# One transformer stack, software-pipelined over 256 groups: the same steps in another order on every engine

### What does this kernel compute?

```
# layer 0: windowed attention (7x7 windows, shifted by 3, 8 heads), then an MLP
y = LN1(x); q, k, v = windows(y) @ qkv_w.T + qkv_b
a = softmax(q*scale @ k.T + position_bias + mask)        # per window and head, 49 x 49
x = x + (a @ v) @ proj_w.T + proj_b
h = LN3(gelu(LN2(x) @ fc1_w.T + fc1_b)); x = x + h @ fc2_w.T + fc2_b
# layer 1: linear attention over the whole image (16 heads of 4 channels)
u = LN(t); q, k, v = u @ W_qkv.T + b
kv = sum over the image of LN(k).T @ LN(v) / 3136
t = t + gelu((q @ kv + u) @ W_proj.T + b_proj) + u
# layer 2: mixture of 8 experts (64 -> 256 -> 64), top 2 by softmax, on LN(t)
y_e = gelu(xn_e @ W1_e + b1_e) @ W2_e + b2_e
t = t + w_1 * y_(e1) + w_2 * y_(e2)
```

### Which lines change?

The lists of all five engines are another arrangement of the same steps. The offsets differ too (the load runs at +4 and the store at -12, before +5 and -10), and `HANDOVER` is rewritten, because the step that used a bank before another is now a different one. No operation, shape, buffer or transfer is different.

```diff
 ORDER = dict(
-    pe="""o1:+1 pT2:+1 fc2:+0 pT3:+1 in5:-9 o2:+1 gT:-9 in6:-9 o3:+1 in7:-9 out0:-9 in8:-9 oT:+1 uT:+0 s0:+2 in9:-9
-          kv:+0 v:+2 s1:+2 onT:+1 in10:-9 in11:-9 out1:-9 in12:-9 G:+0 xnT:-8 in13:-9 proj:+1 mixp0:+0 in14:-9
-          logit:-8 zT:+3 in15:-9 mixp1:+0 in0:-8 mixp2:+0 out2:-9 mixp3:+0 in1:-8 lp:-7 k:+3 z2T:+1 out3:-9 in2:-8
-          q:+3 fc10:+1 in3:-8 fc11:+1 pT0:+2 comb:-9 hT0:+1 pT1:+2 o0:+2 hT1:+1 in4:-8""",
-    dve="""mvx:-8 st30:+0 st31:+0 mv3:+0 st1:+4 fin:-10 oh:-9 z:+3 t:+0 stu:+0 mvu:+0 u:+0 rc:+1 xn:-8 on:+1 sb0:+2
-           mx0:+2 sb1:+2 kvss:+0 mx1:+2 yg0:-9 kvr:+0 kvn:+0 xl:-8 yg1:-9 Gs:+0 sb2:+2 mixd0:+0 x1:+1 st2:+1 lg0:-8
-           mv2:+1 mixd1:+0 mixd2:+0 mx2:+2 sb3:+2 lg1:-8 mixd3:+0 z2:+1 yg2:-9 mx3:+2 keA:+3 lg2:-8 mv1:+4 yg3:-9
-           top:-8 tw:-8 ve:+2 t2:-7 stx:-7""",
-    act="""hnt0:+0 hnt1:+0 h3:-9 pt2:+1 tanh:-9 h4:-9 pt3:+1 h5:-9 gtt:-9 h6:-9 h7:-9 os:+1 uts:+0 h8:-9 xh:-8 h9:-9
-           sq:+0 sd:+0 h10:-9 ot:+1 h11:-9 h12:-9 xs:-8 h13:-9 h14:-9 h15:-9 zt:+3 h0:-8 h1:-8 lpg:-7 kt:+3 z2t:+1
-           exp:+2 qs:+3 ge0:+1 pt0:+2 ge1:+1 h2:-8 pt1:+2""",
-    pool="""r1:+3 tu:-1 rx:-8 pw1:+3 pwx:-8 r3:+0 v0:-8 v1:-8 pw3:+0 v2:-8 ohp:-9 gate:-9 ru:+0 pwu:+0 v3:-8 v4:-8
-            keB:+2 kse:+0 ya0:-9 sub0:+2 x1b:+1 r2:+1 pw2:+1 sub1:+2 sub2:+2 sub3:+2 ya1:-9 ya2:-9""",
-    sp="""gw:-9 sto:-10 gr0:-9 gr1:-9 ld:+5""",
+    pe="""out2:-10 in0:-9 hT0:+0 hT1:+0 in1:-9 out3:-10 pT0:+1 fc2:+0 pT1:+1 o0:+1 q:+2 pT2:+1 o1:+1 in2:-9 gT:-9
+          o2:+1 pT3:+1 in3:-9 comb:-10 o3:+1 in4:-9 uT:+0 in5:-9 oT:+1 kv:+0 s0:+2 onT:+1 out0:-9 in6:-9 in7:-9
+          proj:+1 v:+2 xnT:-8 in8:-9 G:+0 logit:-8 in9:-9 in10:-9 mixp0:+0 s1:+2 mixp1:+0 in11:-9 zT:+3 in12:-9
+          mixp2:+0 out1:-9 mixp3:+0 z2T:+1 in13:-9 lp:-7 in14:-9 k:+3 fc10:+1 in15:-9 fc11:+1""",
+    dve="""mx1:+1 ve:+1 yg1:-10 mx2:+1 t2:-8 mx3:+1 st30:+0 stx:-8 st31:+0 lg2:-9 yg2:-10 mvx:-8 mv3:+0 top:-9 tw:-9
+           st1:+4 oh:-9 yg3:-10 t:+0 stu:+0 keA:+2 mv1:+4 mvu:+0 u:+0 z:+3 xn:-8 rc:+1 on:+1 fin:-10 kvss:+0 sb0:+2
+           sb1:+2 kvr:+0 xl:-8 kvn:+0 x1:+1 st2:+1 mv2:+1 Gs:+0 lg0:-8 yg0:-9 mixd0:+0 mx0:+2 mixd1:+0 sb2:+2 lg1:-8
+           z2:+1 mixd2:+0 sb3:+2 mixd3:+0""",
+    act="""h14:-10 ge0:+0 h15:-10 ge1:+0 exp:+1 hnt0:+0 hnt1:+0 kt:+2 pt0:+1 tanh:-9 pt1:+1 h0:-9 pt2:+1 qs:+2 h1:-9
+           h2:-9 pt3:+1 h3:-9 gtt:-9 os:+1 uts:+0 h4:-9 h5:-9 sq:+0 sd:+0 ot:+1 xh:-8 h6:-9 h7:-9 xs:-8 h8:-9 h9:-9
+           h10:-9 zt:+3 h11:-9 h12:-9 z2t:+1 lpg:-7 h13:-9""",
+    pool="""sub1:+1 ya0:-10 sub2:+1 sub3:+1 r3:+0 rx:-8 pw3:+0 pwx:-8 v0:-8 ohp:-9 ya1:-10 gate:-9 ya2:-10 v1:-8 ru:+0
+            pwu:+0 v2:-8 v3:-8 v4:-8 tu:+0 r1:+4 kse:+0 pw1:+4 keB:+2 x1b:+1 r2:+1 pw2:+1 sub0:+2""",
+    sp="""ld:+4 sto:-12 gw:-9 gr0:-9 gr1:-9""",
 )
 HANDOVER = dict(
...
-    uT="hnT_ready:0:1 hid_ready:0:1 q_ready:2:0 z2T_ready:0:0 zT_ready:2:0 x1_ready:0:0 g_ready:-1:0"
-         " oT_ready:0:0 uT_ready:-1:0",
+    uT="q_ready:2:0 hnT_ready:0:1 hid_ready:0:1 z2T_ready:0:0 zT_ready:2:0 g_ready:-1:0 x1_ready:0:0"
+         " oT_ready:0:0 uT_ready:-1:0",
...
 )
```

More of the change, by code:

```diff
@@ L90 @@
+    sp="""ld:+4 sto:-12 gw:-9 gr0:-9 gr1:-9""",
 )
 HANDOVER = dict(
+    out2="yg_ready:0:1 yg_ready:0:0 y_ready:-1:0 yg_ready:-1:3 yg_ready:-1:2",
+    out3="yg_ready:0:2 yg_ready:0:1 yg_ready:0:0 y_ready:-1:0 yg_ready:-1:3",
+    comb="yg_ready:0:3 yg_ready:0:2 yg_ready:0:1 yg_ready:0:0 y_ready:-1:0",
+    out0="y_ready:-1:0 yg_ready:-1:3 yg_ready:-1:2 yg_ready:-1:1 yg_ready:-1:0",
+    out1="yg_ready:0:0 y_ready:-1:0 yg_ready:-1:3 yg_ready:-1:2 yg_ready:-1:1",
+    hT0="hid_ready:0:0 gelu_ready:-8:0 mix:-1:3 mix:-1:2 mix:-1:1 mix:-1:0 logit_kept:-9:0 xs_ready:-9:0"
+         " kv_ready:-1:0 gateT_ready:-10:0 t_ready:-1:0 hnT_ready:-1:0",
@@ new lines @@
+    fc2="hnT_ready:0:0 hid_ready:0:0 gelu_ready:-8:0 mix:-1:3 mix:-1:2 mix:-1:1 mix:-1:0 logit_kept:-9:0"
+         " xs_ready:-9:0 kv_ready:-1:0 gateT_ready:-10:0 t_ready:-1:0",
+    gT="t_ready:9:0 hnT_ready:9:0 hid_ready:9:0 gelu_ready:1:0 mix:8:3 mix:8:2 mix:8:1 mix:8:0"
+         " logit_kept:0:0 xs_ready:0:0 kv_ready:8:0 gateT_ready:-1:0",
+    kv="gateT_ready:-9:0 t_ready:0:0 hnT_ready:0:0 hid_ready:0:0 gelu_ready:-8:0 mix:-1:3 mix:-1:2 mix:-1:1"
+         " mix:-1:0 logit_kept:-9:0 xs_ready:-9:0 kv_ready:-1:0",
@@ new lines @@
+    xnT="kv_ready:8:0 gateT_ready:-1:0 t_ready:8:0 hnT_ready:8:0 hid_ready:8:0 gelu_ready:0:0 mix:7:3 mix:7:2"
+         " mix:7:1 mix:7:0 logit_kept:-1:0 xs_ready:-1:0",
+    logit="xs_ready:0:0 kv_ready:8:0 gateT_ready:-1:0 t_ready:8:0 hnT_ready:8:0 hid_ready:8:0 gelu_ready:0:0"
+         " mix:7:3 mix:7:2 mix:7:1 mix:7:0 logit_kept:-1:0",
+    mixp0="logit_kept:-8:0 xs_ready:-8:0 kv_ready:0:0 gateT_ready:-9:0 t_ready:0:0 hnT_ready:0:0 hid_ready:0:0"
+         " gelu_ready:-8:0 mix:-1:3 mix:-1:2 mix:-1:1 mix:-1:0",
@@ new lines @@
+    mixp1="mix:0:0 logit_kept:-8:0 xs_ready:-8:0 kv_ready:0:0 gateT_ready:-9:0 t_ready:0:0 hnT_ready:0:0"
+         " hid_ready:0:0 gelu_ready:-8:0 mix:-1:3 mix:-1:2 mix:-1:1",
+    mixp2="mix:0:1 mix:0:0 logit_kept:-8:0 xs_ready:-8:0 kv_ready:0:0 gateT_ready:-9:0 t_ready:0:0"
+         " hnT_ready:0:0 hid_ready:0:0 gelu_ready:-8:0 mix:-1:3 mix:-1:2",
+    mixp3="mix:0:2 mix:0:1 mix:0:0 logit_kept:-8:0 xs_ready:-8:0 kv_ready:0:0 gateT_ready:-9:0 t_ready:0:0"
+         " hnT_ready:0:0 hid_ready:0:0 gelu_ready:-8:0 mix:-1:3",
@@ new lines @@
+    lp="mix:7:3 mix:7:2 mix:7:1 mix:7:0 logit_kept:-1:0 xs_ready:-1:0 kv_ready:7:0 gateT_ready:-2:0"
+         " t_ready:7:0 hnT_ready:7:0 hid_ready:7:0 gelu_ready:-1:0",
+    fc10="gelu_ready:-8:0 mix:-1:3 mix:-1:2 mix:-1:1 mix:-1:0 logit_kept:-9:0 xs_ready:-9:0 kv_ready:-1:0"
+         " gateT_ready:-10:0 t_ready:-1:0 hnT_ready:-1:0 hid_ready:-1:0",
+    hT1="hid_ready:0:1 z2T_ready:0:0 zT_ready:2:0 g_ready:-1:0 x1_ready:0:0 oT_ready:0:0 uT_ready:-1:0"
+         " q_ready:1:0 hnT_ready:-1:1",
@@ new lines @@
+    q="hnT_ready:-2:1 hid_ready:-2:1 z2T_ready:-2:0 zT_ready:0:0 g_ready:-3:0 x1_ready:-2:0 oT_ready:-2:0"
+         " uT_ready:-3:0 q_ready:-1:0",
+    uT="q_ready:2:0 hnT_ready:0:1 hid_ready:0:1 z2T_ready:0:0 zT_ready:2:0 g_ready:-1:0 x1_ready:0:0"
+         " oT_ready:0:0 uT_ready:-1:0",
+    onT="uT_ready:-1:0 q_ready:1:0 hnT_ready:-1:1 hid_ready:-1:1 z2T_ready:-1:0 zT_ready:1:0 g_ready:-2:0"
+         " x1_ready:-1:0 oT_ready:-1:0",
+    proj="oT_ready:0:0 uT_ready:-1:0 q_ready:1:0 hnT_ready:-1:1 hid_ready:-1:1 z2T_ready:-1:0 zT_ready:1:0"
+         " g_ready:-2:0 x1_ready:-1:0",
@@ new lines @@
+    G="x1_ready:1:0 oT_ready:1:0 uT_ready:0:0 q_ready:2:0 hnT_ready:0:1 hid_ready:0:1 z2T_ready:0:0"
+         " zT_ready:2:0 g_ready:-1:0",
+    zT="g_ready:-3:0 x1_ready:-2:0 oT_ready:-2:0 uT_ready:-3:0 q_ready:-1:0 hnT_ready:-3:1 hid_ready:-3:1"
+         " z2T_ready:-3:0 zT_ready:-1:0",
+    z2T="zT_ready:2:0 g_ready:-1:0 x1_ready:0:0 oT_ready:0:0 uT_ready:-1:0 q_ready:1:0 hnT_ready:-1:1"
+         " hid_ready:-1:1 z2T_ready:-1:0",
+    fc11="z2T_ready:0:0 zT_ready:2:0 g_ready:-1:0 x1_ready:0:0 oT_ready:0:0 uT_ready:-1:0 q_ready:1:0"
+         " hnT_ready:-1:1 hid_ready:-1:1",
@@ L94 @@
+    pT0="vexp_ready:0:0 o_ready:-1:0 pT_ready:-1:3 pT_ready:-1:2 pT_ready:-1:1 pT_ready:-1:0",
+    pT1="pT_ready:0:0 vexp_ready:0:0 o_ready:-1:0 pT_ready:-1:3 pT_ready:-1:2 pT_ready:-1:1",
     pT2="pT_ready:0:1 pT_ready:0:0 vexp_ready:0:0 o_ready:-1:0 pT_ready:-1:3 pT_ready:-1:2",
@@ L97 @@
     v="o_ready:-1:0 pT_ready:-1:3 pT_ready:-1:2 pT_ready:-1:1 pT_ready:-1:0 vexp_ready:-1:0",
[L98 to L127, removed]
@@ L128 @@
-    comb="yg_ready:0:3 yg_ready:0:2 yg_ready:0:1 yg_ready:0:0 y_ready:-1:0",
-    uT="hnT_ready:0:1 hid_ready:0:1 q_ready:2:0 z2T_ready:0:0 zT_ready:2:0 x1_ready:0:0 g_ready:-1:0"
-         " oT_ready:0:0 uT_ready:-1:0",
[L131 to L146, removed]
+    o0="kT_ready:1:0 score_bias:0:3 score_bias:0:1 o_kept:-1:0",
     s0="score_bias:-1:2 score_bias:-1:0 | o_kept:-1:0 kT_ready:0:0 score_bias:-1:3 score_bias:-1:1",
@@ L149 @@
     k="score_bias:-1:3 score_bias:-1:1 o_kept:-2:0 kT_ready:-1:0",
-    o0="kT_ready:1:0 score_bias:0:3 score_bias:0:1 o_kept:-1:0",
 )
```

### What does the profiler show before the change?

The page is one execution under the profiler, slowest core; times in us unless marked ns, Lnnn a source line. Parts: engine busy times, 40 slices in busy tenths (PEclk is TensorE's granted clock), DMA queues, the critical chain, the costliest instruction groups (busy, mean ns, idle before and its releaser), DMA issues. The chain is left out here.

```text
span 8551.3 us, 254939 instructions
## 1 busy us (share of the span) xinstructions
PE 7998.7 (94%) x77810; PEld 5197.8 (61%) x77810; DVE 6646.8 (78%) x26070; ACT 6253.5 (73%) x10999; POOL 4618.5 (54%) x7940
## 2 busy tenths in 40 slices
PE   6799999999999999999999999999999999999987
PEld 5566666666666666666666666666666666666652
DVE  4467788878887888878888888888888788788762
ACT  2367777777777777777777777777777777777764
POOL 1245555555555555555555555555555555555542
PEclk9999999999999999999999999999999999999998
DMA  0001111111111111111111111111111111111111
GB/s 23 4 25 30 35 31 35 35 35 35 31 35 35 35 35 32 35 35 35 31 35 35 35 32 35 35 35 33 33 36 35 34 32 35 36 35 31 35 28 40
DMA packets 216035, 281.52 MB, mean 33 GB/s; under 512 B 30372, under 2 KB 214217, under 8 KB 214345
## 3 DMA queue, kind: packets, MB, share of 16 engines
q1 hardware_dynamic: 214600, 264.20, 10.9%
HBM read 235.04 MB, written 28.90 MB: 31 GB/s over the span
## 5 line engine op out<-in xcount | busy, mean ns | idle before, releaser
L1281 ACT ACTIVATE ht<-ps,be 128x392 f32<-128x392 f32 x4096 | 2346.6, 586 | 561.3 <-PE ps L697 344.4
L707 PE MATMUL ps<-ht,we 128*64 128x392 f32 x8192 | 1587.7, 509 | 17.9 <-DVE yg L1035 17.6
L697 PE MATMUL ps<-xs,we_hi 128*128 128x392 f16 x4096 | 1384.3, 338 | 97.4 <-ACT ht L1281 96.1
L697 PE MATMUL ps<-xs,we_lo 128*128 128x392 f16 x4096 | 1358.7, 332 | 0.0
L1088 POOL TENSOR_TENSOR sc<-sc,mx 113x392 f32<-113x392 f32 x1024 | 916.4, 905 | 429.1 <-DVE mx L872 429.1
L697 PEld LDWEIGHTS ps<-xs,we_hi 128*128 128x128 f16 x4096 | 407.2, 99 | 880.7 <-issue 535.4
L707 PEld LDWEIGHTS ps<-ht,we 128*64 128x64 f32 x8192 | 501.7, 137 | 698.8 <-issue 617.2
L1105 POOL TENSOR_TENSOR kvsd<-kvsd,cs 98x128 f32<-98x128 f32 x256 | 102.5, 400 | 1328.9 <-ACT kvsd L1247 1328.9
L1074 POOL TENSOR_TENSOR rs<-ve,cs 98x4 f32<-98x4 f32 x768 | 790.7, 1030 | 21.4
L1174 ACT ACTIVATE pt<-ps 98x392 f32<-98x392 f32 x1024 | 513.6, 502 | 320.6 <-PE ps L557 302.2
L1035 DVE SCALAR_TENSOR_TENSOR yg<-ps,be,gb 128x392 f32<-128x392 f32 x1024 | 625.3, 611 | 121.7 <-DMA gb<-gates 63.8
(11 more groups left out here) (185 smaller groups left out, 19025.9 us busy)
## 6 DMA issues: line engine op xcount, KB each, us to landing
gb<-gates SPq DMA_DIRECT2D x1024, 196.0 KB, 3.7
xg<-in_x SPq DMA_DIRECT2D x256, 98.0 KB
out_y<-yo SPq DMA_DIRECT2D x256, 98.0 KB
gates<-gtt SPq DMA_DIRECT2D x256, 12.2 KB
bias<-in_rel SPq DMA_DIRECT2D x1, 1200.5 KB
bias<-in_w SPq DMA_DIRECT2D x2, 512.0 KB
gb<-in_amask SPq DMA_DIRECT2D x2, 300.1 KB
we<-in_w SPq DMA_DIRECT2D x1, 512.0 KB
```

The source lines that it names most:

```text
L697: last = pe.matmul(pH[b % 2][:, 0:GTOK], we1[half][:, 128 * b:128 * (b + 1)], xs[:, g.j % 2, :], start=(half == 0), stop=(half == 1))
L707: last = pe.matmul(pY[C * e:C * (e + 1), 0:GTOK], we2[:, b, :], ht[:, b % 8, :], start=(h == 0), stop=(h == 1), skip_group_check=True)
L1281: act.activation(ht[:, b % 8, :], pH[b % 2][:, 0:GTOK], ACT.Gelu, bias=be1[:, b:b + 1], scale=1.0 / WSCALE).then_inc(S["h_ready"], 1)
```

### What were the times without the change?

| | before |
|---|---|
| time, median of 3 | 8549.95 us (8541.93 to 8550.66) |
| profiled execution | 8553.12 us, span 8551.3 us |
| PE busy over the span | 7998.7 us (94%), 77810 matmuls |
| DVE / ACT / POOL busy | 6646.8 (78%) / 6253.5 (73%) / 4618.5 (54%) |
| 4000 to 5000 us: PE / DVE / ACT / POOL busy | 955.78 / 817.69 / 774.32 / 573.17 us |
| granted clock, mean | 0.984 |
| DMA | 281.52 MB, mean 33 GB/s |

### What did the forecast say?

TensorE was taken to bound the steady part. New waits before uT and proj, perhaps at logit, less 0.6 us of old waits, were netted to about +1.0 us in each of 256 groups, +250 us: 8800 us, range 8630 to 8900.

### Faster or slower?

Faster: a run takes 3.2% less time than it did.

The kernel with the new order takes 8267.67 us (median, 8261.15 to 8274.04), the one before 8545.94 us in the same comparison: ratio 0.9681, 95% interval 0.9669 to 0.9694. It is 3.2% faster; 8800 us, slower, was forecast.

What follows compares the result with a forecast made beforehand.

Steps and rivals of the forecast that it cites:

- TensorE bounds the steady part, and what decides is which waits it meets.: Steady groups: TensorE busy 955.8 of 1000 us, work unchanged at 29.8 to 30.0 us per group, so only its waits matter.
- The old order adds about 0.6 us of waits.: TensorE, old order: about 0.6 us waits per group, 0.35 behind the table load before the expert GELU; all gone in new order.
- A wait of about 1.0 before uT: From fc2 to uT: keA and mv1 lengthen VectorE's chain to about 7.8 us against 6.8 of TensorE steps; wait about 1.0.
- proj waits 0.6 to 0.8: Proj can start 4.8 us after kv, TensorE has only 4.2 us of steps; wait 0.6 to 0.8 us.
- The further 0.2 us at logit: TensorE at logit: a further wait of 0.2 us may arise in the new order.
- Net about +1.0 us in each of 256 groups.: Whole kernel: new waits less the old order's 0.6 us give about +1.0 us per group, +250 us.
- The other side in the prediction: Strongest case for faster: VectorE has missed slack, about 0.3 us less per group, 8470 us; faster by over 0.2% got 0.12.
- removal of the wait and neighbouring expert inputs: TensorE: losing the wait behind the table load before the expert GELU, with expert inputs adjacent, leaves about 0.3 us less per group.
- the two new waits: TensorE's waits before uT and proj; the faster case required them to come to under 0.3 us together.

### Why was the prediction wrong?

**Main cause of the outcome.** The kernel became 3.2% faster for two reasons that isolated edits of the old order reproduce. First, VectorE's normalization z2 no longer runs beside GpSimd's softmax subtractions: 303 ns per instruction instead of 529, four of them per group. In the old order z2 lies on one chain, from the attention's projection on TensorE over x1, variance, power, z2, maximum, subtraction, exponential and qs to the second half of fc1 on TensorE, which waits on it. With two subtractions moved out of its way on GpSimd, and nothing else, the old order took 8421.3 us instead of 8540.5, and the ordinary time per group inside the hardware loop fell from 31.01 to 30.48 us; the new order has 30.52. Second, in the unrolled groups before and after the loop the old order puts the table load of the exponential (1.28 us) on that chain, and TensorE waits about 1.0 us per group for it before fc1, with stretches at half clock behind the gap. The new order has the exponential behind both GELU halves of the MLP and qs far behind it, so fc1 waits for neither. With the load made early in those groups as well, the gap fell to 0.16 us and the old order took 8338.1 us instead of 8547.7. The last 75 us between the profiled executions lie at the edge of the loop (39), behind the last group's square root (20) and in the first 32 groups (16); they were not isolated. Nor was the first cause put back into the new order. There the waits are others than in the cured old order: none before zT (0.29 us), but 0.61 instead of 0.34 us before the expert inputs and 0.19 before proj. All gaps together come to 0.80 against 0.81 us, so that the two times per group agree to 0.04 us is in part a coincidence.

Point by point:

- *"TensorE bounds the steady part, and what decides is which waits it meets."* Right as a frame: the mean step less its gaps, the work, is 29.9 us before and 29.8 after, within the forecast 29.8 to 30.0, and the gaps fell from 1.19 to 0.80 us per group.
- *"The old order adds about 0.6 us of waits."* Wrong by half: they come to 1.19 us. The 0.6 were read from one group, and that one also held the four small products of an image's end. In an ordinary group there are 0.3 us each before zT and z2T (the transposes of the two normalized inputs) and 0.2 before the gate's transpose, of which the 0.6 held only a part: 30.0 and 0.6 fall 0.4 short of the 31.0 us that a group takes. So about 0.6 us of waits per group were missed. Nor are all old waits gone: those of the kind that was named, for ScalarE before an expert input, grew from 0.35 to 0.61 us per group.
- *"A wait of about 1.0 before uT"* (the transpose of u, behind fc2 and VectorE's chain, into which keA and mv1 had been put). This is the step that failed most. The wait is zero in every ordinary group. u ends 7.01 us after fc2 starts, so uT could start at about 7.1 us, not 7.8: VectorE's chain grew by 0.85 us and not by the 1.54 of keA and mv1 together. keA took 0.92 us (1.16 had been read from one group), mv1 held up the next variance by 0.29 us instead of 0.38, and 0.24 us of keA went into time that the old chain spent between the statistics of u and their variance anyway, 0.16 of it idle. TensorE's own steps in between take 7.06 us instead of 6.8, and it waits 0.60 us before in2 for ScalarE inside the same stretch, so it comes to uT 7.66 us after fc2, when u is long there. With keA and mv1 moved behind the variance of u the new order took 8270.0 us, no change.
- *"proj waits 0.6 to 0.8"* (for the square root and the copy ot behind kv). The 4.8 us from kv were right to 0.03; the gap is 0.17 us. TensorE's steps in between were taken as 4.2 us, and are 4.6: in the old order kv took 0.88 us and the transpose of on 0.28, and where they now stand 1.02 and 0.46. The further 0.2 us at logit did not come.
- *"Net about +1.0 us in each of 256 groups."* Measured: -0.49 per ordinary group. The terms as written add up to more than 1.0: 1.0, 0.6 to 0.8 and 0.2, less 0.6, is 1.2 to 1.4. And waits were priced one by one and added, as if each were independent. In the old order, the waits before z2T and fc1 are stations of one chain behind proj. With expert inputs put ahead of zT, z2T and gT the old order lost 0.57 us per group of waits there, but 0.24 came back before fc1 and 0.09 before the expert inputs, and as the fc1 gap of the unrolled groups and the time at half clock grew, it took 8609.6 us, 0.7% more. The prediction did not look for the chain.
- *What it had no term for:* the length of an instruction that depends on what another engine does beside it; the unrolled groups, 47 of 256, with 31.97 us per step instead of 31.01 once the pipeline is full, which the old trace shows; and the clock. The time at half clock fell from 284 to 63 us. At the 0.45 us per us that the unrolled groups show this is, as an estimate, 100 of the 287 us, in part counted above already.
- *The other side in the prediction* (8470 us, "removal of the wait and neighbouring expert inputs") pointed the right way, with 0.3 us per group, and faster was given 0.12. Its condition held, since the two new waits come to 0.19 us together. Its reason did not: the wait that it took away grew, and the gain came from waits that it did not name.

### What carries over to other kernels?

When engines run fixed lists, follow a wait of the bounding engine back through the other engines until it closes, and price that chain, not the gap: of 0.57 us of gaps filled early here, 0.33 came back at later joins. On that chain look at the mean of each instruction against its shortest; where VectorE takes two or three times its minimum, see what GpSimd does in that moment, and move that into GpSimd's idle time. Off the chain the same clash can stay: the new order has it at z of layer 0 and at keA, where nothing waits. And read a trace at several places (unrolled part, inside the loop, its edge) and in more than one group before taking one as typical.

### What did the runs show of the hardware?

- A `tensor_scalar` of 98x64 float32 on VectorE takes 0.30 us alone, 0.76 or 0.88 us when GpSimd has begun a two-input subtraction of 113x392, and 1.56 us at the head of three such subtractions in a row. The subtraction itself stays at 0.84 us then. Where VectorE's two-input keA had begun 0.15 us ahead of it, the subtraction took 1.14 us and keA stayed at 0.55 (in over 200 of the 256 groups of the old order). In both cases the one that started later took longer. The recorded start does not always tell which is held up: in the new order the last instruction of z is recorded 0.12 us ahead of GpSimd's tu (0.72 us), and it is z that takes 0.89 us and ends 0.05 us behind tu. z2 as a whole took 0.97, 1.43, 2.00 and 2.80 us beside none, one, two and three subtractions.
- A table load on ScalarE took 1.28 us each of 1015 times, and the activation behind it as a rule began 0.01 us after its end. The Trainium skill, page "ScalarE: Activation LUTs", section "What ACT_TABLE_LOAD costs", gives 1283 ns for the load and about 1380 ns of drain on top, 2.66 us per switch. The trace agrees with the first figure; the second does not show here, and the measurement decides. Whether a load waits together with its activation differs between unrolled and looped code of the same step: in the unrolled groups the load came after the wait for the last subtraction, with ScalarE idle for 1.10 us ahead of it, and in the loop it started 1.0 us before that subtraction ended.
- In the unrolled groups of the old order a gap of 1.1 us of TensorE was followed by 3.4 to 13.7 us at 1.2 GHz in some groups, not in all. With the gap at 0.16 us, the granted clock stayed at 2.4 GHz from 450 to 1100 us.
- At the boundary of two passes of the loop, once in 16 groups, TensorE stood still for 3.0 to 3.7 us in the old order and 1.9 to 2.3 in the new, mostly with 6.8 us at half clock behind it in the old and 3.4 or none in the new.
